# Dense expert output products in three fp32r passes, shared front buffers and a new order of steps

**Profiler page.** The page is one execution under the profiler, slowest core; times in us unless marked ns, Lnnn a source line. Parts: engine busy times, 40 slices in busy tenths (PEclk is TensorE's granted clock), DMA queues, the critical chain, the costliest instruction groups (busy, mean ns, idle before and its releaser), DMA issues.

```text
span 122.6 us, 2088 instructions
## 1 busy us (share of the span) xinstructions
PE 111.5 (91%) x608; PEld 88.4 (72%) x608; DVE 83.3 (68%) x285; ACT 61.7 (50%) x154; POOL 49.9 (41%) x64
## 2 busy tenths in 40 slices
PE   5949989998899999999999999779999997999970
PEld 5938977896699969988677574458888874574740
DVE  0499857997995882999598997844353320628992
ACT  0234379994964689735532105446767673130210
POOL 1278222999904241242000057777830000378600
PEclk9995999999999999999999999999999999999998
DMA  3888992000000000001107952122596112022104
GB/s 100 252 245 301 372 420 120 5 0 3 0 0 5 0 0 0 0 0 38 50 5 271 243 193 47 51 60 64 84 71 86 43 45 67 24 51 56 43 24 171
DMA packets 8075, 11.06 MB, mean 90 GB/s; under 512 B 1416, under 2 KB 5512, under 8 KB 8064
## 3 DMA queue, kind: packets, MB, share of 16 engines
q1 hardware_dynamic: 6320, 8.60, 20.8%
q0 software_dynamic: 736, 1.51, 8.2%
q10 hardware_dynamic: 1008, 0.82, 2.3%
HBM read 9.14 MB, written 1.79 MB: 89 GB/s over the span
## 4 chain that ended last, share of the span: by engine, by line
PE 36%; issue 25%; DVE 15%; POOL 13%; DMA 5%; ACT 2%; POOLq 1%; SPq 1%; DVEq 0%
POOL hr L426 9%; PE bank L1056 6%; PE bank L1070 6%; PE bank L992 4%; POOL yg L433 3%; DMA x<-x_in 3%; DVE y L546 3%; PE bank L981 3%; PE bank L983 3%; PE bank L982 3%; DMA yg<-y_dram,pos_id 2%; PE bank L1227 2%; PE bank L1068 2%; PE bank L1024 2%; PE bank L1220 1%
## 5 line engine op out<-in xcount | busy, mean ns | idle before, releaser
L426 POOL DMA_INDIRECT hr<-xf_dram,row_id x15 | 14.5, 964 | 19.7 <-DVE row_id L676 15.4
L405 POOL TENSOR_TENSOR rstd<-ve,mhalf 128x2 f32<-128x2 f32 x16 | 11.2, 697 | 20.8 <-DVE ve L495 20.4
L919 ACT ACTIVATE hid<-bank 128x512 f32<-128x512 f32 (+1 forms) x17 | 9.6, 572 | 19.9 <-PE bank L983 13.7
L1220 PE MATMUL bank<-hid,ex 128*128 128x512 f32 (+1 forms) x36 | 15.4, 549 | 0.3 <-DVE hid L717 0.3
L433 POOL DMA_INDIRECT yg<-y_dram,pos_id x8 | 8.0, 996 | 17.9 <-DMA y_dram<-ys 15.8
L717 DVE TENSOR_TENSOR hid<-hid,bank 128x512 f32<-128x512 f32 (+1 forms) x17 | 10.9, 653 | 5.5 <-PE bank L983 3.7
L981 PE MATMUL bank<-xfT_hi,ex_hi 128*128 128x512 f32 x32 | 14.4, 449 | 0.0
L411 POOL TENSOR_TENSOR ex_lo<-ex,ex_hi 128x512 fp32r<-128x512 f32 x8 | 10.0, 1280 | 6.9 <-ACT ex_hi L816 6.9
L699 DVE TENSOR_TENSOR bhid<-bhid,bank 128x256 f32<-128x256 f32 x15 | 6.3, 422 | 9.3 <-ACT bhid L898 9.0
L983 PE MATMUL bank<-xfT_hi,ex_lo 128*128 128x512 f32 x32 | 12.6, 393 | 0.0
L982 PE MATMUL bank<-xfT_lo,ex_hi 128*128 128x512 f32 x32 | 12.5, 390 | 0.0
(11 more groups left out here) (146 smaller groups left out, 252.1 us busy)
## 6 DMA issues: line engine op xcount, KB each, us to landing
ex<-experts_in SPq DMA_DIRECT2D x4, 768.0 KB, 9.8
pall<-p_dram SPq DMA_DIRECT2D x8, 256.0 KB, 5.3
x<-x_in SPq DMA_DIRECT2D x4, 128.0 KB, 3.2
cx<-ctx_in SPq DMA_DIRECT2D x4, 128.0 KB, 3.4
w<-w_in SPq DMA_DIRECT2D x2, 256.0 KB, 5.0
y_dram<-kv SPq DMA_DIRECT2D x8, 64.0 KB, 2.5
y_dram<-ys SPq DMA_DIRECT2D x7, 64.0 KB, 1.5
wa<-wa_in ACTq DMA_DIRECT2D x1, 256.0 KB, 4.0
```

Source lines behind the costliest of these rows:

```text
L405: pool.tensor_tensor(rstd[:, norm, tok(b)], ve[:, norm, tok(b)], mhalf[:, :], ALU.pow).then_inc(rstd_done[norm], 1)
L426: pool.indirect_dma_start(gathered(j), None, xf_dram[:, :], bass.IndirectOffsetOnAxis(row_id[:, j:j + 1], 0)).then_inc(ld_chunk[j // CHUNK ...
L1220: mm = pe.matmul(y_bank(v, i)[:, tokens], ex[:, v, cut], hid[:, u % HID_SLOTS, tokens], start=(c == 0), stop=(c == ECH - 1))
```

**Timings so far.**

| | before |
|---|---|
| median of 3 runs (lowest to highest) | 124.56 us (124.22 to 124.79) |
| the profiled execution: its own time / span in the profile | 124.35 us / 122.6 us |
| mean granted TensorE clock | 0.983 |
| PE (TensorE matmul) busy | 111.5 us, 91% of the span |
| PEld (TensorE weight load) busy | 88.4 us, 72% |
| DVE (VectorE) busy | 83.3 us, 68% |
| ACT (ScalarE) busy | 61.7 us, 50% |
| POOL (GpSimd) busy | 49.9 us, 41% |
| dense output products on PE (L1220), 36 records | 15.4 us |
| low parts of the expert weights on POOL (L411), 8 | 10.0 us |
| row gathers (L426), 15 / y gathers (L433), 8 on POOL | 14.5 us / 8.0 us |

**Reference program.**

```python
x = x + tanh(g_xattn[0]) * xattn(layernorm(x), ctx_1024, ...)   # AFT with a band of 32, then a 128-512-128 feed forward
x = x + tanh(g_ffn[0]) * ffn(layernorm(x), w12, w3, gate_w)

def ffn(x, w12, w3, gate_w):                       # E = 8 experts, H = 256
    scores = einsum('btd,ed->bte', x, gate_w)
    topk_scores, topk_idx = top_k(scores, 2)
    topk_probs = softmax(topk_scores)
    total_probs = sum(one_hot(topk_idx, E) * topk_probs[..., None], axis=-2)
    h12 = einsum('btd,ehd->bteh', x, w12)
    h1, h2 = h12[..., :H], h12[..., H:]
    hidden = silu(h1) * h2
    expert_out = einsum('bteh,edh->bted', hidden, w3)
    return sum(total_probs[..., None] * expert_out, axis=-2)
```

**Patch.** The third weights of all experts are split into a high part (ScalarE) and a low part (GpSimd), beside the first two. Each dense hidden tile but the last is split in the same way: the high part by ScalarE, the low part by GpSimd for units 0 to 10 and by VectorE for units 11 to 14. The dense output product of units 0 to 14 is then the sum of three fp32r passes in place of one fp32 product; unit 15 stays fp32. Dense hidden tiles have three slots in place of four. Eight front buffers hold two batches in place of four, so that batches 2 and 3 wait for the last reader of batches 0 and 1. The spread routing weights are waited for in two groups of four in place of four of two. All step numbers are new.

```diff
 STEP_AT = {
-    "key maximum": (21, 22, 28, 29),
-    "aft": (36, 43, 64, 68),
-    "y": (41, 52, 79, 81),
-    "z1 stats": (62, 63, 84, 86),
-    "n1": (66, 69, 85, 88),
-    "top 2": (128, 139),
-    "route": (130, 160),
+    "key maximum": (12, 32, 33, 34),
+    "aft": (30, 48, 67, 68),
+    "y": (52, 53, 71, 72),
+    "z1 stats": (54, 55, 75, 88),
+    "n1": (63, 64, 82, 92),
+    "top 2": (130, 138),
+    "route": (131, 232),
...
-WEIGHTS_AT = {"band": 4, "exp": 10, "ew": 11, "gate low": 34, "order": 67, "rank": 144, "inverse": 152, "owners": 167}
-HI_AT = [23, 35, 38, 39, 53, 57, 58, 59]
-LO_AT = [32, 37, 46, 47, 48, 77, 78, 82]
-IN_AT = [112, 120, 126, 127, 142, 143, 147, 148, 155, 156, 166, 247, 255, 257, 276, 277]
-HID_AT = [119, 122, 132, 135, 140, 141, 145, 154, 159, 164, 168, 252, 254, 256, 273, 274]
-OUT_AT = [131, 136, 146, 150, 161, 162, 163, 246, 249, 253, 259, 260, 266, 267, 280, 281]
-SUM_AT = [157, 158, 169, 248, 262, 263, 272, 283]
-GATHER_AT = [133, 149, 151, 153, 198, 199, 202, 205, 206, 220, 221, 229, 250, 251, 258]
-CHUNK_AT = [165, 170, 175, 186, 197, 207, 222, 227]
-BLOCK_IN_AT = [172, 173, 179, 181, 183, 189, 194, 200, 208, 212, 217, 224, 228, 232, 236]
-BLOCK_OUT_AT = [180, 188, 191, 195, 204, 211, 214, 219, 226, 231, 235, 240, 242, 244, 245]
-Y_GATHER_AT = [261, 264, 265, 268, 269, 270, 279, 282]
-ROWS_AT = [271, 278]
-HID_SLOTS = 4
+WEIGHTS_AT = {"band": 5, "exp": 11, "ew": 29, "order": 62, "gate low": 96, "rank": 146, "inverse": 152, "owners": 157}
+HI_AT = [25, 31, 36, 40, 44, 45, 51, 81]
+LO_AT = [16, 43, 49, 50, 65, 66, 74, 80]
+IN_AT = [122, 123, 128, 129, 140, 144, 148, 149, 165, 169, 176, 276, 282, 285, 286, 287]
+HID_AT = [120, 121, 132, 135, 142, 145, 154, 160, 161, 173, 174, 273, 277, 278, 281, 284]
+SPLIT_AT = [124, 133, 137, 143, 153, 155, 170, 171, 219, 227, 237, 275, 279, 283, 289]
+OUT_AT = [136, 147, 150, 151, 168, 177, 179, 184, 272, 274, 280, 293, 295, 296, 297, 298]
+SUM_AT = [158, 164, 181, 251, 270, 288, 291, 294]
+GATHER_AT = [162, 163, 166, 167, 185, 193, 199, 200, 201, 202, 207, 216, 217, 218, 221]
+CHUNK_AT = [172, 178, 191, 203, 211, 225, 234, 244]
+BLOCK_IN_AT = [182, 183, 187, 192, 196, 208, 213, 222, 226, 231, 238, 243, 247, 252, 264]
+BLOCK_OUT_AT = [190, 195, 204, 209, 215, 223, 230, 235, 240, 245, 250, 263, 267, 269, 271]
+Y_GATHER_AT = [254, 255, 256, 257, 258, 260, 261, 262]
+ROWS_AT = [290, 292]
+HID_SLOTS = 3
+LO_SLOTS = 3
+SHARED = 2
...
-        kv = sb("kv", [P, B, TPB, 2, D])
+        kv = sb("kv", [P, SHARED, TPB, 2, D])
-        hr = sb("hr", [P, B, HCH, T])
+        hr = sb("hr", [P, SHARED, HCH, T])
...
+        w3_hi, w3_lo = sb("w3_hi", [P, E, ECH * D], F32R), sb("w3_lo", [P, E, ECH * D], F32R)
+        hid_hi, hid_lo = sb("hid_hi", [P, HID_SLOTS, HALF], F32R), sb("hid_lo", [P, LO_SLOTS, HALF], F32R)
...
             def split_low(e):
                 pool.wait_ge(whi_done, e + 1)
-                pool.tensor_tensor(ex_lo[:, e, :], ex[:, e, 0:2 * EH], f32(ex_hi[:, e, :]),
-                                   ALU.subtract).then_inc(wlo_done, 1)
+                w12, w3 = slice(0, 2 * EH), slice(2 * EH, EXPERT_COLS)
+                pool.tensor_tensor(ex_lo[:, e, :], ex[:, e, w12], f32(ex_hi[:, e, :]), ALU.subtract)
+                pool.tensor_tensor(w3_lo[:, e, :], ex[:, e, w3], f32(w3_hi[:, e, :]), ALU.subtract).then_inc(wlo_done, 1)
+            def hidden_low(u):
+                pool.wait_ge(hidhi_done, u + 1)
+                if u >= LO_SLOTS:
+                    pool.wait_ge(y_ready, u - LO_SLOTS + 1)
+                slot = u % HID_SLOTS
+                pool.tensor_tensor(hid_lo[:, u % LO_SLOTS, :], hid[:, slot, :], f32(hid_hi[:, slot, :]),
+                                   ALU.subtract).then_inc(hidlo_done, 1)
...
+            def late_hidden_low(u):
+                dve.wait_ge(hidlo_done, u)
+                dve.wait_ge(hidhi_done, u + 1)
+                dve.wait_ge(y_ready, u - LO_SLOTS + 1)
+                slot = u % HID_SLOTS
+                dve.tensor_tensor(hid_lo[:, u % LO_SLOTS, :], hid[:, slot, :], f32(hid_hi[:, slot, :]),
+                                  ALU.subtract).then_inc(hidlo_done, 1)
...
             def add_expert(v):
-                dve.wait_ge(p_back[e // 2], 32)
+                dve.wait_ge(p_back[e // (E // 2)], 16 * (E // 2))
...
             def split_high(e):
                 act.wait_ge(ld_ex[e // 2], 16)
-                copy(ex_hi[:, e, :], ex[:, e, 0:2 * EH]).then_inc(whi_done, 1)
+                copy(ex_hi[:, e, :], ex[:, e, 0:2 * EH])
+                copy(w3_hi[:, e, :], ex[:, e, 2 * EH:EXPERT_COLS]).then_inc(whi_done, 1)
...
             def copy_kv(b):
                 act.wait_ge(kvT_ready, b + 1)
+                if b >= SHARED:
+                    act.wait_ge(aft_ready, b - SHARED + 1)
...
             def silu(u):
-                    act.wait_ge(y_ready, u - HID_SLOTS + 1)
+                    act.wait_ge(hidlo_done, u - HID_SLOTS + 1)
...
+            def hidden_high(u):
+                act.wait_ge(hid_done, u + 1)
+                if u >= HID_SLOTS:
+                    act.wait_ge(y_ready, u - HID_SLOTS + 1)
+                copy(hid_hi[:, u % HID_SLOTS, :], hid[:, u % HID_SLOTS, :]).then_inc(hidhi_done, 1)
...
             def expert_out(u):
-                cut = slice(2 * EH + D * c, 2 * EH + D * c + D)
+                if u < UNITS - 1:
+                    pe.wait_ge(hidlo_done, u + 1)
                 for i, tokens in enumerate(parts(u + ECH - 1 - c)):
-                    pe.wait_ge(hid_done, u + (i if u == UNITS - 1 else 0) + 1)
-                    mm = pe.matmul(y_bank(v, i)[:, tokens], ex[:, v, cut], hid[:, u % HID_SLOTS, tokens],
-                                   start=(c == 0), stop=(c == ECH - 1))
+                    into, slot, cut = y_bank(v, i)[:, tokens], u % HID_SLOTS, slice(D * c, D * c + D)
+                    if u < UNITS - 1:
+                        mm = product(into, w3_hi[:, v, cut], w3_lo[:, v, cut], hid_hi[:, slot, tokens], hid_lo[:, u % LO_SLOTS, tokens],
+                                     first=(c == 0), last=(c == ECH - 1))
+                    else:
+                        pe.wait_ge(hid_done, u + i + 1)
+                        mm = pe.matmul(into, ex[:, v, 2 * EH + D * c:2 * EH + D * c + D], hid[:, slot, tokens],
+                                       start=False, stop=True)
```

More of the change, by code:

```diff
@@ L66 @@
 STEP_AT = {
[L67 to L71, removed]
-    "key maximum": (21, 22, 28, 29),
-    "ekv": (24, 27, 30, 31),
-    "ek and ekv transposed": (25, 33, 54, 55),
-    "x + beta": (26, 44, 45, 50),
-    "aft": (36, 43, 64, 68),
-    "y": (41, 52, 79, 81),
-    "emb + bo": (49, 51, 60, 61),
-    "attention": (56, 65, 80, 87),
-    "z1 stats": (62, 63, 84, 86),
-    "n1": (66, 69, 85, 88),
@@ L82 @@
[L82 to L93, removed]
-    "top 2": (128, 139),
-    "route": (130, 160),
-    "probs transposed": (137,),
-}
@@ L107 @@
-GATHER_AT = [133, 149, 151, 153, 198, 199, 202, 205, 206, 220, 221, 229, 250, 251, 258]
-CHUNK_AT = [165, 170, 175, 186, 197, 207, 222, 227]
-BLOCK_IN_AT = [172, 173, 179, 181, 183, 189, 194, 200, 208, 212, 217, 224, 228, 232, 236]
-BLOCK_HID_AT = [171, 174, 178, 184, 185, 192, 193, 201, 210, 215, 216, 223, 233, 237, 238]
-BLOCK_T_AT = [176, 182, 187, 190, 196, 203, 209, 213, 218, 225, 230, 234, 239, 241, 243]
-BLOCK_OUT_AT = [180, 188, 191, 195, 204, 211, 214, 219, 226, 231, 235, 240, 242, 244, 245]
@@ L113 @@
-Y_GATHER_AT = [261, 264, 265, 268, 269, 270, 279, 282]
-ROWS_AT = [271, 278]
-HID_SLOTS = 4
+    "x stats": (0, 2, 10, 14),
+    "emb transposed": (1, 3, 18, 21),
+    "keys and values": (4, 9, 24, 26),
+    "emb + bo": (6, 42, 58, 60),
+    "emb": (7, 8, 27, 28),
+    "key maximum": (12, 32, 33, 34),
+    "query": (13, 15, 46, 47),
+    "ek and ekv transposed": (17, 38, 57, 59),
+    "ekv": (19, 35, 39, 41),
+    "x + beta": (20, 22, 23, 37),
+    "aft": (30, 48, 67, 68),
+    "y": (52, 53, 71, 72),
@@ new lines @@
+    "z1 stats": (54, 55, 75, 88),
+    "attention": (56, 61, 78, 86),
+    "n1": (63, 64, 82, 92),
+    "a": (69, 70, 89, 100),
+    "feed forward 0": (73, 79, 93, 102),
+    "a + b2": (76, 87, 91, 103),
+    "feed forward 1": (77, 90, 101, 108),
+    "z2 stats": (83, 95, 107, 116),
+    "z2 times gamma": (84, 98, 109, 117),
+    "feed forward 2": (85, 97, 105, 119),
+    "x1": (94, 99, 110, 118),
+    "xf": (104, 106, 115, 126),
+    "xf transposed": (111, 114, 125, 134),
+    "xf low": (112, 113, 156, 159),
@@ new lines @@
+    "scores": (127, 139),
+    "top 2": (130, 138),
+    "route": (131, 232),
+    "probs transposed": (141,),
+}
+WEIGHTS_AT = {"band": 5, "exp": 11, "ew": 29, "order": 62, "gate low": 96, "rank": 146, "inverse": 152, "owners": 157}
[3 more added lines that the diff above has]
+HID_AT = [120, 121, 132, 135, 142, 145, 154, 160, 161, 173, 174, 273, 277, 278, 281, 284]
@@ new lines @@
+SPLIT_AT = [124, 133, 137, 143, 153, 155, 170, 171, 219, 227, 237, 275, 279, 283, 289]
```

(92 more changed lines are left out.)

**Outcome.** The kernel now needs 3.0% more time.

| | before | changed |
|---|---|---|
| median (lowest to highest), 10 runs each | 124.47 us (123.6 to 126.08) | 128.36 us (127.09 to 129.01) |
| ratio to before, 95% interval | | 1.0304 [1.0265, 1.0342] |
| span of the profiled execution | 122.6 us | 126.2 us |
| PE / DVE / ACT / POOL busy | 111.5 / 83.3 / 61.7 / 49.9 us | 109.7 / 90.5 / 71.8 / 70.3 us |
| mean granted TensorE clock | 0.983 | 0.963 |

The change made the kernel 3.0% slower. TensorE has less to do, as meant, and is idle longer; GpSimd has 20 us more.

A forecast was written before the change was run, and what follows sets the result against it. TensorE was taken as nearly full, with the routing to the row gathers and the y gathers behind the last block sharing the end. Terms -0.4 - 1.0 + 0.7 = -0.7 us gave 123.9 us, range 121.9 to 126.3.

The forecast's parts named there:

- Three passes at 0.70 us beat one fp32 product at 0.86 us: Dense output products of 15 units: three fp32r passes take 0.16 us less than one fp32 product, 2.4 us of TensorE.
- TensorE time saved behind the last block buys little: Behind the last block, y gathers hide about half the saving; ahead of it, 6.0 us becomes 5.6 us, 0.4 us gained.
- The front loses 0.7 us to the splits of the third weights: Front, 17 to 33 us: third weights' high parts on busy ScalarE, low parts on GpSimd, 0.7 us of delay.
- The gathers start 1 us sooner, for one product and one hidden tile less ahead of them: Routing: one output product fewer ahead of ranking, no hidden tile between ranking and row numbers; gathers start 1 us sooner.
- Two low parts between the fourth and fifth gather cost nothing, since the blocks keep TensorE busy: GpSimd's gather queue: two hidden low parts of 1.28 us each; blocks should be busy meanwhile, so nothing counted.
- late gathers as the way to the other side: GpSimd subtractions hold up row gathers by 2.6 us, front ScalarE-bound, no gain: 126.5 us; chance of slower 0.33.

**Why the prediction was wrong.**

The prediction was 0.7 us faster, 123.9 us, with a range up to 126.3 us; the kernel took 128.36 us, 1.0304 [1.0265, 1.0342] of before.

**The main cause.** The low parts of the dense hidden tiles, 1.29 us each on GpSimd, stand beside the ranking (VectorE's steps that give each routed row its place among the blocks) and inside GpSimd's queue of row gathers. With the eleven subtractions cut to 8 of 512 columns, and everything else left as changed, the kernel took 125.28 us, 1.0096 [1.0049, 1.0144] of before. In the traces the time from the first dense input pass to the last sum grew from 68.83 to 72.03 us, by 3.20 us; the cut gave 2.61 us of that back, and reading the block owners late as well another 0.71 us. With only the six subtractions ahead of the gathers cut the traces show 0.89 us less, with only the five between and behind them 1.36 us; in the times neither alone is resolved (127.72 and 127.50 us).

The chain of waits of the changed kernel runs through these steps, from the stretched ranking by way of the gathers to the blocks:

```profile
66.26 0.90 DVE start L676
...
69.67 0.87 DVE owner_id L710
...
76.71 0.57 POOL hid_lo L427
...
91.11 4.80 DMA hr<-xf_dram,row_id
...
95.95 0.44 PE bank L1195 x2
```

The gather at 91.11 us is the fourteenth; before it started at 88.00 us. From 51 to 126 us the profile names no wait of TensorE for a low part that GpSimd made, so it is not the output products themselves that were held up.

**Point by point.**

- *Three passes at 0.70 us beat one fp32 product at 0.86 us.* Held: the passes start 0.23 us apart, and TensorE's busy time fell from 111.5 to 109.7 us.
- *TensorE time saved behind the last block buys little.* Held, and the tail even grew. From the last block's output to the start of the last sum it took 103.15 to 120.01 us before, 16.86 us, and 106.19 to 123.58 us after, 17.39 us; with any part of the low parts cut, or the owner read moved, it stayed at 17.39 to 17.41 us. The last y gather starts as long behind the last block's output as before (115.13 - 103.15 = 11.98 and 118.19 - 106.19 = 12.00 us), and before, the last rows were added when it landed, at 117.70 us. Now VectorE also makes the late low parts. It is busy without a gap from 116.99 us on, and is still at a dense sum when the rows are due: by the median of 2.6 us from issue to landing I estimate 120.8 us, and they are added from 121.30 us. TensorE meanwhile waits 1.23 us for the low part of unit 14 that starts at 118.32 us:

```profile
118.32 0.69 DVE L748 TENSOR_TENSOR hid_lo<-hid,hid_hi 128x512 fp32r<-128x512 f32 x1
118.92 1.14 DVE L730 SCALAR_TENSOR_TENSOR x<-yg,pw,x 128x128 f32<-128x128 f32 x4
119.97 0.68 DVE L757 TENSOR_TENSOR pall<-pall,bank 128x512 f32<-128x512 f32 x1
120.69 0.69 DVE L764 TENSOR_TENSOR acc<-acc,pall 128x512 f32<-128x512 f32 x1
121.30 1.13 DVE L730 SCALAR_TENSOR_TENSOR x<-yg,pw,x 128x128 f32<-128x128 f32 x4
```

- *The front loses 0.7 us to the splits of the third weights.* Not resolved. The first dense pass started 0.37 us later (before, then changed):

```profile
51.18 0.48 PE L981 MATMUL bank<-xfT_hi,ex_hi 128*128 128x512 f32 x1
...
51.55 0.47 PE L1034 MATMUL bank<-xfT_hi,ex_hi 128*128 128x512 f32 x1
```

  But in the kernel before with only the owner read moved, whose front is the same, it started at 49.63 us. A loss of that size fits the times: the median rose by 128.36 - 124.47 = 3.89 us, and the traces show 3.20 us behind the first dense pass.
- *The gathers start 1 us sooner, for one product and one hidden tile less ahead of them.* This step failed. From the first dense pass to the first gather it took 71.46 - 51.18 = 20.28 us before and 71.71 - 51.55 = 20.16 us after, 0.12 us less. The way to the ranking did get shorter, from 14.05 to 13.12 us, but the ranking beside GpSimd's subtractions took 6.00 in place of 5.18 us, since a tensor-scalar and a cast of VectorE took 0.89 and 0.87 us in place of 0.17 and 0.16 us, each ending with a subtraction. With the low parts of units 0 to 5 cut the ranking took 4.96 us and the first gather came after 19.08 us, 1.20 us sooner than before: the estimate was close for the path ahead of the gathers, and left out what stands beside it.
- *Two low parts between the fourth and fifth gather cost nothing, since the blocks keep TensorE busy.* This step failed too. The subtractions of units 6 and 7 hold GpSimd from 76.71 to 79.25 us, the fifth gather starts at 79.41 for 76.74 us before, and VectorE's dense sum beside them takes 2.92 in place of 0.69 us. With the low parts of units 6 to 10 alone cut, the stretch from the row numbers to the last block fell from 35.52 to 34.16 us. How much of that is the gather queue and how much VectorE was not separated. The prediction named late gathers as the way to the other side, and its 2.6 us is what the fifth gather lost (2.67 us). But its price for that case, 126.5 us, is 123.9 + 2.6 and so still holds the 0.7 us of gain that the case was to be without; without it the sum is 124.56 + 2.6 = 127.2 us, and the range ended at 126.3 us, below both.
- *Not in the prediction at all: the read of the 15 block owners into TensorE's registers.* The new order puts it right behind the product that inverts the ranking. TensorE stood idle for 3.1 us, and its passes then ran 0.43 us apart at the lower clock (0.51 from 72.5 to 76 us) until about 76 us. Moved early in the same way, it made the kernel before slower: 125.97 us, 1.0174 [1.0079, 1.0268]. In the changed kernel, moving it back alone won nothing that could be measured (128.0 us, 1.0332 [1.0242, 1.0422]), because the same microseconds were then spent waiting for gathers (2.0 us) and for VectorE (1.1 us). With the low parts cut as well the kernel took 124.69 us, 1.0078 [1.0030, 1.0127]: in the traces 69.42 - 68.71 = 0.71 us less than with the low parts cut alone, in the times not resolved.

The two losses run side by side between 69 and 80 us, so neither can be read from its own idle time. With both undone the trace takes 68.71 us from the first dense pass to the last sum, 0.12 us less than before (68.83 us), although its tail is 0.55 us longer. The 0.8% that is left in the times would then lie ahead of the first dense pass, in the front. That reading is argued from the traces, not tested, and it is weak: in the kernel before with the owner read early the traces show 2.33 us more and the times only 1.64 us (125.97 for 124.33 us).

**What to carry to other kernels.**

An engine with idle time is not free to take work if another engine on the critical chain meets it at a shared resource: look at what would run beside the new instructions, and compare the same tiny instruction in both traces, since a 0.17 us step that takes 0.89 us names its blocker by when it ends. When a long idle gap of the busiest engine opens up, don't price the change by the gap: undo it alone first, since another chain may be as late and take its place. Where the start of a program varies, count from an event just ahead of the change: counted so, stretches that nothing touched agree within 0.05 us, while the front's end moved by 1.5 us between two executions. In a reordered list of steps, check also the steps that compute nothing, such as register reads, against what they wait for.

**What the runs showed of the hardware.**

- GpSimd takes 1.29 us for the subtraction of a 128 x 512 tile with both inputs in SBUF, VectorE 0.69 us; and an instruction of VectorE beside it can be held until it ends: a sum of two SBUF tiles took 2.92 us for 0.69, a tensor-scalar on 8 columns 0.89 us for 0.17. VectorE's multiplications with an input in PSUM were not stretched: those of the dense hidden tiles have a mean of 651 ns, 653 ns before.
- From the end of the cast that writes the 15 owners to TensorE's next matmul it took 2.1 us in these kernels, where the read stood right ahead of it: 70.54 to 72.63 us in the changed kernel, 68.49 to 70.58 us with the low parts cut, 68.14 to 70.24 us in the kernel before with the read moved early.
- TensorE's passes ran at 0.43 us, the 1.2 GHz level, behind idle gaps of 3.1, 1.85 and 2.3 us, in the last two (low parts cut; kernel before with the read early) only after a few passes at 0.23 to 0.31 us. A gap of that size doesn't always do it: with the low parts of units 0 to 5 alone cut the gap was 1.85 us too, and the granted clock stayed at 1.00 from 69 to 90 us. In the kernel before, whose longest gap between matmuls from 62 to 80 us was 0.8 us, it stayed at 1.00 as well.
